# Latent attention: the score mask is added by VectorE on the way to SBUF instead of by TensorE

### What does this kernel compute?

```python
q_nope = (q_c @ W_uq).reshape(b, lq, H, HD).transpose(0, 2, 1, 3)
q_rope = _rope((q_c @ W_qr).reshape(b, lq, H, R).transpose(0, 2, 1, 3), lq)
scores = (einsum('bhqd,bkhd->bhqk', q_nope, k_nope) + einsum('bhqr,bkr->bhqk', q_rope, k_rope)) * scale
good = (k_ids <= qs) & (k_ids >= qs - LOOKBACK)          # qs: segment id of the query
scores = where(good[:, None, :, :], scores, NEG)         # NEG = -1e30
attn = softmax(scores)
out = einsum('bhqk,bkhd->bqhd', attn, v).reshape(b, lq, H * HD) @ W_o
```

### Which lines change?

The mask tile becomes plain f32. TensorE no longer adds it to the scores with a product of identity and mask. VectorE adds it instead, from the PSUM bank of the scores into the SBUF tile of the probabilities, and then takes the maximum from there; ScalarE's exponentials read that tile and write it in place. TensorE's next scores wait for the addition instead of for the exponentials.

```diff
-        self.mask = sb("mask", [P, BATCHES, P], F32R)
+        self.mask = sb("mask", [P, BATCHES, P])
...
                 pe.wait_ge(q_sum, 2 * S + h + 1)
                 if not known_before(it, i, 1):
-                    pe.wait_ge(exp_done, GROUP * (2 * S - 1 + h))
+                    pe.wait_ge(masked, 2 * S - 1 + h)
...
-                    pe.matmul(sc_ps[h][:, c], q[:, i % 2, h, c], z.key[:, h, at], start=(b == 0), stop=False,
-                              skip_group_check=True)
-                pe.matmul(sc_ps[h][:].rearrange("p (b k) -> p b k", b=GROUP), e.ident_r[:],
-                          z.mask[:, ds(it * GROUP, GROUP)], start=False, stop=True, skip_group_check=True)\
-                    .then_inc(scores_done, 1)
+                    mm = pe.matmul(sc_ps[h][:, c], q[:, i % 2, h, c], z.key[:, h, at], start=(b == 0), stop=True,
+                                   skip_group_check=True)
+                mm.then_inc(scores_done, 1)
...
-                act.activation(prob[:, i % 2, h, b], sc_ps[h][:, b * P:(b + 1) * P], ACT.Exp, bias=nmax[:, i % 2, h, b:b + 1],
+                act.activation(prob[:, i % 2, h, b], prob[:, i % 2, h, b], ACT.Exp, bias=nmax[:, i % 2, h, b:b + 1],
                                accum_out=sums[:, i % 2, h, b:b + 1]).then_inc(exp_done, 1)
...
                     ve.wait_ge(scores_done, 2 * S + h + 1)
-                    ve.tensor_reduce(nmax[:, i % 2, h], by_batch(sc_ps[h][:]), X_AXIS, ALU.max, negate=True).then_inc(max_done, 1)
+                    if not known_before(it, i, 2):
+                        ve.wait_ge(pT_done, 2 * (S - 2) + h + 1)
+                    ve.tensor_tensor(prob[:, i % 2, h], by_batch(sc_ps[h][:]), z.mask[:, ds(it * GROUP, GROUP)],
+                                     ALU.add).then_inc(masked, 1)
+                    ve.wait_ge(masked, 2 * S + h + 1)
+                    ve.tensor_reduce(nmax[:, i % 2, h], prob[:, i % 2, h], X_AXIS, ALU.max, negate=True).then_inc(max_done, 1)
```

More of the change, by code:

```diff
@@ L1450, in phase_latent_attention @@
         rot_proj, rot_done, q_proj, cos_done, q_sum = (sem(n) for n in ("rot_proj", "rot_done", "q_proj", "cos_done", "q_sum"))
-        scores_done, max_done, exp_done, rec_done, norm_even, norm_odd = (
-            sem(n) for n in ("scores_done", "max_done", "exp_done", "rec_done", "norm_even", "norm_odd"))
+        scores_done, masked, max_done, exp_done, rec_done, norm_even, norm_odd = (
+            sem(n) for n in ("scores_done", "masked", "max_done", "exp_done", "rec_done", "norm_even", "norm_odd"))
         pT_done, pT_out, pv_done, c_hid, c_lod, wo_done, added, val_in = (
```

### What did one profiled run look like?

The page is one execution under the profiler, slowest core; times in us unless marked ns, Lnnn a source line. Parts: engine busy times, 40 slices in busy tenths (PEclk is TensorE's granted clock), DMA queues, the critical chain, the costliest instruction groups (busy, mean ns, idle before and its releaser), DMA issues. The chain is left out here.

```text
span 1742.8 us, 25938 instructions
## 1 busy us (share of the span) xinstructions
PE 1557.5 (89%) x9584; PEld 1348.2 (77%) x9584; DVE 924.6 (53%) x1700; ACT 611.2 (35%) x1821; POOL 687.6 (39%) x535
## 2 busy tenths in 40 slices
PE   2579999999999868999999999968999999578887
PEld 2469999989999857777777777756899998467776
DVE  6543443333346755333333333455666666599995
ACT  0334444444444432222222222233555555211111
POOL 4114430421335521272726354241444443165654
PEclk9779999999999968999999999979999999788888
DMA  5020110010000010010100100040000000000000
GB/s 199 1 102 1 73 49 1 1 50 1 1 1 1 1 54 1 1 54 1 53 0 22 31 0 0 0 172 2 2 1 2 0 1 1 0 4 10 9 12 15
DMA packets 13899, 40.43 MB, mean 23 GB/s; under 512 B 1648, under 2 KB 8112, under 8 KB 12144
## 3 DMA queue, kind: packets, MB, share of 16 engines
q1 hardware_dynamic: 12960, 36.43, 6.1%
q10 hardware_dynamic: 848, 2.76, 0.4%
HBM read 37.09 MB, written 2.10 MB: 22 GB/s over the span
## 5 line engine op out<-in xcount | busy, mean ns | idle before, releaser
L1034 POOL TENSOR_TENSOR in_lo<-inner,in_hi 128x512 fp32r<-128x512 f32 x100 | 128.4, 1284 | 295.8 <-ACT in_hi L993 295.8
L1017 DVE TENSOR_TENSOR gated<-m_bank,silu 128x512 f32<-128x512 f32 x100 | 69.1, 691 | 280.1 <-PE m_bank L795 279.1
L601 POOL TENSOR_TENSOR b_prob<-b_prob,b_rec 128x512 f32<-128x512 f32 x64 | 66.7, 1042 | 304.8 <-DVE b_rec L570 304.8
L988 ACT ACTIVATE silu<-m_bank 128x512 f32<-128x512 f32 x100 | 59.7, 598 | 354.5 <-PE m_bank L795 354.5
L793 PE MATMUL m_bank<-m_hT_hi,m_hi 128*128 128x512 f32 x400 | 158.3, 396 | 0.1
L794 PE MATMUL m_bank<-m_hT_lo,m_hi 128*128 128x512 f32 x400 | 157.6, 394 | 0.0
L795 PE MATMUL m_bank<-m_hT_hi,m_lo 128*128 128x512 f32 x400 | 157.2, 393 | 0.0
L515 ACT ACTIVATE b_prob<-b_prob,b_nmax 128x128 f32<-128x128 f32 x256 | 99.3, 389 | 85.6 <-DVE b_nmax L564 85.6
L793 PE MATMUL m_bank<-m_hi,in_hi 128*128 128x256 f32 x400 | 122.1, 305 | 0.2 <-POOL in_lo L1034 0.2
L1567 ACT ACTIVATE t_prob<-t_bank,t_nmax 128x128 f32<-128x128 f32 x256 | 90.3, 368 | 90.6 <-DVE t_nmax L1641 90.6
L795 PE MATMUL m_bank<-m_hi,in_lo 128*128 128x256 f32 x400 | 111.7, 279 | 0.0
(11 more groups left out here) (307 smaller groups left out, 4593.7 us busy)
## 6 DMA issues: line engine op xcount, KB each, us to landing
m_raw<-in_w_moe SPq DMA_DIRECT2D x20, 448.0 KB, 3.5
w_raw<-in_w_attn SPq DMA_DIRECT2D x6, 1024.0 KB, 5.2
fw_raw<-in_w_ffn SPq DMA_DIRECT2D x1, 3072.0 KB, 10.5
fw_raw<-in_w_moe SPq DMA_DIRECT2D x5, 448.0 KB, 9.3
X<-in_x SPq DMA_DIRECT2D x4, 512.0 KB, 13.4
fw_raw<-in_ctxT ACTq DMA_DIRECT2D x1, 2048.0 KB, 12.3
a_ctxn<-in_ctx SPq DMA_DIRECT2D x1, 2048.0 KB, 19.2
w_raw<-in_w_attn SPq DMA_DIRECT2D x1, 2048.0 KB, 17.2
```

What stands on the lines that cost most here:

```text
L601: pool.tensor_tensor(prob[:, h], prob[:, h], over_groups(rec[:, j % 2, h]), ALU.mult).then_inc(norm_done, 1)
L988: act.activation(silu[:, i % 2], g_ps[i % 2][:], ACT.Silu).then_inc(silu_done, 1)
L1017: ve.tensor_tensor(gated[:, par], u_ps[par][:], silu[:, par], ALU.mult).then_inc(gated_done, 1)
L1034: pool.tensor_tensor(in_lo[:, i % RING], inner[:, i % 2], in_hi[:, i % RING].bitcast(F32), ALU.subtract).then_inc(in_lod, 1)
```

### How long did it take before?

| what | value |
| --- | --- |
| time, 3 runs | 1745.67 us median (1745.41 to 1755.78) |
| span of the profiled execution | 1742.8 us |
| PE busy over the span | 1557.5 us (89%) |
| DVE, ACT, POOL busy | 924.6 (53%), 611.2 (35%), 687.6 us (39%) |
| 1240 to 1280 us, in the latent attention | PE 40.00 of 40.00 us, DVE 24.98, ACT 20.92, POOL 19.15, PE clock 1.00 |
| maximum of the latent scores (L1641, from PSUM) | 690 ns each |
| exponential of the latent scores (L1567, from PSUM) | 368 ns each |

### Did it help?

The edit cost 1.9% of the run time.

| | before | with the change |
| --- | --- | --- |
| time, 4 runs each | 1748.27 us median (1745.41 to 1755.78) | 1782.91 us median (1777.95 to 1786.5) |
| ratio | | 1.0188, 95% interval 1.0157 to 1.0219 |
| span of the profiled execution | 1742.8 us | 1784.7 us |
| turns of the latent attention, first to last (31 steps) | 260.0 us | 291.1 us |
| an ordinary turn | 8.55 to 8.58 us | 9.20 us |

The change makes the kernel 1.9% slower, about 33 us by the ratio. A turn is measured here from one start of ScalarE's copy `t_c_hi` to the next. The 31 steps between the 32 turns account for 31.1 us. The two profiled spans differ by 42 us, but some 11 us of that arises before the latent attention, in code that the change does not touch.

A forecast was written before the change was run, and what follows sets the result against it. TensorE was taken as the bound, with an equally long chain through ScalarE's copy. Growth of 0.69 + 0.03 + 0.12 - 0.22 = about 0.62 us over 32 turns gives 20 us, taken as 19: 1765 us, range 1751 to 1775.

The forecast's parts named there:

- the wait had no slack: TensorE's wait for ScalarE's copy before transposing h = 1: copy ends 1256.79, load starts 1256.90, so no slack left.
- the mask products: Two per turn on TensorE, said to hold it 0.31 us each; only the first lies on the chain through the copy.
- The opposite case: Copy wait has unseen slack: TensorE regains 32 x 2 x 0.31 = 20 us, 1726 us; faster by over 1% had chance 0.08.
- the price of an ordinary turn: Chain through ScalarE's copy in the latent attention grows by 0.69 + 0.03 + 0.12 - 0.22 = about 0.62 us a turn.
- The addition with the step to the maximum: Added to the chain on VectorE: 0.69 us for the addition, about 0.03 us for the maximum to wait for it.
- The four exponentials from SBUF: On ScalarE, 389 ns each against 368; 0.08 to 0.16 us more for four, taken as 0.12.
- scores that were complete earlier: Scores of h = 0 on TensorE complete at 1253.81 instead of 1254.03, 0.22 us earlier without the first mask product.
- VectorE, at about 7 of 9 us a turn, stays off the limit: In the latent attention VectorE, busy about 7 of 9 us a turn, was claimed not to become the limit.
- the multiplication of one turn by 32: Growth of about 0.62 us a turn, taken over the 32 turns of the latent attention, gives 20 us.
- the start loses less: First turns of the latent attention, at a lower clock, lose less; with possible hidden slack, 20 us became 19.

### Why was the prediction right about the direction and wrong about the size?

The prediction said slower by 19 us, from 1745.67 to 1765 us, at most 1775. Measured were 1782.91 us against 1748.27, about 33 us more by the ratio.

**The main cause.** TensorE waits for ScalarE. ScalarE copies the transposes of the first head to SBUF only behind the four exponentials of the next turn, and TensorE needs that copy before it can transpose the second head into the same bank. The change puts VectorE's addition ahead of the maximum, and so ahead of these exponentials. TensorE's wait there grew from 6.4 us in all to 45.1 us, and an ordinary turn from 8.58 to 9.20 us. That the place of the copy is what counts is shown by one run: with the copy moved ahead of the exponentials and nothing else, the changed kernel took 1735.93 us instead of 1782.91, and an ordinary turn 7.95 us instead of 9.20.

**Right: the wait had no slack.** The prediction took it that the chain through the copy was as long as TensorE's work, though TensorE was shown as busy for 40.00 of 40 us. With the mask products taken out and nothing put in, TensorE had 0.46 us less to do in a turn, and the turn fell by 0.24 us, from 8.58 to 8.34. With the copy moved ahead of the exponentials in the kernel before, the turn fell to 8.43 us, so the copy was even the longer of the two. The opposite case that the prediction named, 1726 us with slack in the copy, is ruled out by both.

**Right, by terms that partly cancel: the price of an ordinary turn.** It was put at 0.62 us, and the turns went from 8.58 to 9.20 us. The addition with the step to the maximum took 0.72 us as forecast. The four exponentials from SBUF took 1.55 us against 1.38, so 0.17 us more and not 0.12; scores that were complete earlier gave 0.23 back, and the copy was quicker by about 0.03.

**Wrong in size, without effect on the forecast: the mask products.** They were put at 0.31 us each on TensorE. The scores of a turn, up to the first transposes, took 2.25 us with them and 1.78 us after the change, so a product was worth about 0.23 us. By an estimate from that, the opposite case would have given some 15 us instead of 20, about 1731 us.

**Wrong: "VectorE, at about 7 of 9 us a turn, stays off the limit".** This is the step that failed, and with it the multiplication of one turn by 32. Ordinary turns make 31 x 0.62 = 19.2 us; the 31 turns lost 31.1. The share was about right, 7.02 us busy in the 9 us from 1284 to 1293, but what idle time was left lay behind the additions: ahead of them VectorE had lost the 1.1 us that it used to wait for the scores. Part of that went to its division of the second head's probabilities, which rose from 1.05 to 1.68 us in the mean. In the timeline of a changed turn GpSimd's second addition runs from 1292.84 to 1294.12, the division starts at 1292.87 and ends at 1294.68, 0.56 us after GpSimd is done; on its own the division takes 0.69 to 0.71 us. Before the change it started inside GpSimd's first addition and took 1.08 us, and the second addition, which started inside the division, took 1.51 us instead of 1.28. This is what the Trainium skill says under "SBUF — State Buffer", "Who interferes with whom": a VectorE instruction with two SBUF inputs contends with a GpSimd instruction that reads SBUF, and whichever has the shared pair first keeps it while the other blocks. The trace agrees: the division that started 0.03 us behind the addition took 1.81 us against 0.69.

With that, VectorE's extra work at a group border, 1.27 us for the finished group, and the statistics in the last group, 0.74 us a turn, went straight into the chain from the scores to the copy. The border turns took 10.3 to 11.9 us. That this slowed division carries 7.6 us of the loss is shown by cutting GpSimd's second addition to 8 columns: the division took 0.71 us, ordinary turns stayed at 9.20, the 31 turns fell from 291.1 to 283.5 us, and the kernel from 1782.91 to 1771.41. The same cut in the kernel before moved its 31 turns by 0.01 us. Some 3.2 of these 7.6 us are two falls of the clock behind the longer waits (below). Another 2.8 us lie in the last two turns, which have no projections left to fill the wait: 19.9 us together in that same run against 15.9 before, where two ordinary turns would have lost 1.2. TensorE waited 2.4 us for the copy in each instead of 1.3, and the clock fell to 0.66 behind both waits, where it had stayed at 1.00. 19.2, 7.6 and 2.8 make 29.6 of the 31.1 us; the rest lies in turns of 9.3 to 9.6 us at the borders and in the first one.

**Wrong: the start loses less.** The prediction let the first turns lose less because of a lower clock. The first step between turns went from 7.24 to 8.09 us, so it lost more than an ordinary one.

**Not foreseen: the clock.** Two border turns had the same wait, TensorE idle for 2.10 and for 2.12 us. Behind the first the granted clock was 0.63 over 3 us and the turn took 11.85 us; behind the second it stayed 1.00 and the turn took 10.27. Two turns of the last group, one behind the other, both had a wait of 1.58 us: the first kept the clock and took 9.73 us, the second lost it and took 11.32. One fall of the clock cost 1.6 us both times. In the last group the clock was 0.66 in three windows of 5 us, two of them in the last two turns.

**Still open.** With the copy first, border turns of 8.5 to 8.85 us remained in the changed kernel. In those of 8.83 to 8.85 us TensorE waited 0.62 to 0.65 us for VectorE, which comes to the rotary product of the queries only behind its addition to X, both mask additions and both maxima, so VectorE is what they wait for by the trace. How much of that is the slowed division was not isolated: cutting GpSimd's second addition there did not free it, since it then met the first one.

### What carries over to other kernels?

Work taken off the busiest engine is only a gain if the engine that gets it is not ahead of a wait of the busiest one; a timeline of one turn shows that wait even where the busy share reads 100%. Before multiplying one turn by their number, look for turns in which the receiving engine has extra work, and check what its two-input instructions will meet on GpSimd in the new schedule. Where a copy that frees a bank stands behind work of the next turn, try its place first: here that order alone turned a change that cost 1.9% into a kernel 0.7% faster than before.

### What did the runs show of the hardware that was not expected?

VectorE's 128x512 division with both inputs in SBUF took 0.69 to 0.71 us alone, 1.05 in the mean where it met the end of a GpSimd addition, and 1.7 to 1.8 us where it started 0.03 to 0.1 us after one. The other way round, a GpSimd addition that started inside the division took 1.51 us instead of 1.28. The addition of the mask, with one input in PSUM, took 0.68 us throughout.

The same wait of TensorE, 2.1 us, was followed by a fall to 1.2 GHz in one turn and not in another of the same execution. The same held for two waits of 1.58 us, one turn apart.

ScalarE's 128x128 exponential took 390 ns from SBUF and 368 ns from PSUM; four in a row took 1.55 and 1.38 us. The distance of their starts, 0.38 to 0.40 us against 0.34 to 0.35, is what counts, and not the length of one: in the kernel before with the copy first, the exponentials from PSUM read 391 ns in the mean, at starts 0.34 to 0.35 us apart.

A 128x512 matmul of TensorE that added the mask, 0.31 us from its start to that of the next matmul, was worth 0.23 us: the eight 128x128 matmuls ahead of it took 0.81 us to its start, and 0.89 us when it was gone.
